# Part preparation in pieces over steps 1 to 15, one-column opening of the unit banks, first unit ahead of the logits

### What is the reference?

```
h = relu(layernorm(x))
H = h @ W.T                                      # attention layer
logits = w * leaky_relu((H@a_src)[src] + (H@a_dst)[dst])
ex = exp(logits - segment_max(logits, src)[src])
Z = segment_sum(H[dst] * (ex / segment_sum(ex, src)[src]), src)
x = x + elu(layernorm(where(has_edge, Z, H) + h))
h = relu(layernorm(x))                           # message layer
for each half of the edges (its own W1, b1, W2, b2):
    m = relu(concat(h[src], edge_attr, req) @ W1 + b1) @ W2 + b2
    h_half = segment_sum(m, dst)
x = x + relu(((1 + eps) * h + h_half0 + h_half1) @ Wu + bu)
```

### Which lines change?

- The preparation of parts two to four was done whole: masks and first slots in steps 1, 3 and 5, ranks and places with all fills in steps 2, 4 and 6, and the tables of all parts in step 7. It is now five pieces a part over steps 1 to 5, 6 to 10 and 11 to 15, with the tables in step 16. The fills are issued in four pieces a part, and the long fill of the rest is four shorter ones.
- The count groups, 4 a step in steps 1 to 6 and 8 after that, are now 7 and 6 a step; three of five have both one-hots made by VectorE. They stand in two or three places of a step.
- The banks of a unit are opened by a product of one column outside the data instead of one over all 390 columns; the closing product uses the same column.
- In a step the first unit stands ahead of the logits on VectorE and ahead of the transposition on TensorE; on ScalarE the weights follow the eviction of the second unit.

```diff
@@ -89,9 +89,12 @@
 CS = TS // CT
 QB = 4
 GB = 3
+RANKED = ((0, 3), (3, 7), (7, 10), (10, 13))
+FILLED = ((0, 7), (7, 14), (14, 20), (20, 26))
 CD = HALF // CT
 EB = 3
 ROWB = -(-QS * RR * RWA // RW)
+assert RANKED[-1][1] == NC // 2 and FILLED[-1][1] == NC and SLACK % len(FILLED) == 0 and NT // BC == 102
 assert TQ * NQ == NT and UQ * NQ == NU and SQ * NQ == STEPS and B == 2 * GD
 assert NG * G0 * P >= TQ * P + NC * (G0 * P - 1) - G0 * P + 1
 assert (TU - 1 + LAG) <= SQ + LAG - 1
@@ -150,9 +153,15 @@
 
 def counted_at(n):
 
-    first = sum(4 if k <= 6 else 8 for k in range(1, n))
-    many = 0 if n < 1 or n >= SQ else 4 if n <= 6 else 8
-    return [(g, g % 2 == 0 if n <= 6 else g % 4 != 0) for g in range(first, min(first + many, NT // BC))]
+    first = sum(7 if k <= 6 else 6 for k in range(1, n))
+    many = 0 if n < 1 or n >= SQ else 7 if n <= 6 else 6
+    return [(g, g % 5 < 3) for g in range(first, min(first + many, NT // BC))]
+
+
+def prepared_at(n):
+
+    q, k = divmod(n - 1, 1 + len(RANKED))
+    return (q + 1, k) if n >= 1 and q + 1 < NQ else (None, None)
 
 
 def build(nc, a, out, scr):
@@ -434,25 +443,26 @@
             sp.dma_start(winb, scr["base"][0:1, :].to_broadcast([P, NT // GT])).then_inc(s["winr"], 16)
             sp.dma_start(small[0:1, 48:252], scr["base"][1:2, :]).then_inc(s["winr"], 16)
 
-            def fill(q):
+            def fill(q, blocks):
 
                 h, w = (0, RWA) if q < QS else (1, RW)
                 sp.wait_ge(s["fl"], q + 1)
-                for k in range(NC):
+                for k in blocks:
                     v = sp.value_load(fillr[0:1, q, k:k + 1], min_val=0, max_val=2 * RR - G0 * P)
                     sp.dma_start(rec[h][bass.ds(v, G0 * P), :].rearrange("(t p) w -> p t w", p=P),
                                  fillrow[:, 0:w].rearrange("p (o w) -> p o w", o=1).to_broadcast([P, G0, w])
                                  ).then_inc(s_fill[q], 16)
 
-            def fill_rest(q):
-
+            def fill_rest(q, piece):
+
+                m = SLACK // len(FILLED)
                 h, w = (0, RWA) if q < QS else (1, RW)
                 v = sp.value_load(fillr[0:1, q, 32 + NB:32 + NB + 1], min_val=0, max_val=2 * RR - SLACK * P)
-                sp.dma_start(rec[h][bass.ds(v, SLACK * P), :].rearrange("(t p) w -> p t w", p=P),
-                             fillrow[:, 0:w].rearrange("p (o w) -> p o w", o=1).to_broadcast([P, SLACK, w])
+                sp.dma_start(rec[h][bass.ds(v + m * P * piece, m * P), :].rearrange("(t p) w -> p t w", p=P),
+                             fillrow[:, 0:w].rearrange("p (o w) -> p o w", o=1).to_broadcast([P, m, w])
                              ).then_inc(s["zps"], 16)
 
-            fill(0)
+            fill(0, range(NC))
             sp.wait_ge(s["bases"], 1)
             passes = sp.value_load(npass[0:1, 1:2], min_val=1, max_val=NPD)
 
@@ -475,7 +485,7 @@
                     for name, n in (("tabs", NQ), ("pos", NQ), ("cntw", 16), ("rels", 2)):
                         sp.wait_ge(s[name], n)
                 if i == 0:
-                    sp.wait_ge(s["zps"], 16 * (1 + NQ))
+                    sp.wait_ge(s["zps"], 16 * (1 + NQ * len(FILLED)))
                     for r in range(NR):
                         sp.wait_ge(s_sc[r], 16 * GD * scattered(q + 1, r))
                 if t >= ROWS:
@@ -500,7 +510,6 @@
                 sp.wait_ge(s_hst[k], 32 * len(range(k, ng_h, NHP)))
             window(0)
             window(1)
-            fill_rest(0)
             for n in range(LAST):
                 if turn_at(n + 1) is not None:
                     load_rows(turn_at(n + 1))
@@ -510,9 +519,12 @@
                         edge_columns(n + 1)
                     window(2 * n + 2)
                     window(2 * n + 3)
-                if n in (2, 4, 6):
-                    fill(n // 2)
-                    fill_rest(n // 2)
+                if n < len(FILLED):
+                    fill_rest(0, n)
+                q, k = prepared_at(n)
+                if k:
+                    fill(q, range(*FILLED[k - 1]))
+                    fill_rest(q, k - 1)
                 if n == SQ - 1:
                     sp.wait_ge(s["cntp"], 1)
                     sp.dma_start(scr["cnt"].rearrange("(k r) -> k r", r=R), mcnt).then_inc(s["cntw"], 16)
@@ -836,7 +848,7 @@
                     unit_out(2 * n)
                 if 2 * n < QU:
                     edges_out(2 * n)
-                for g, mine in counted_at(n):
+                for g, mine in counted_at(n)[0:4]:
                     if not mine:
                         count_group(g, n_a[0])
                         n_a[0] += 1
@@ -844,9 +856,14 @@
                     src_column(turn_at(n + 1))
                 if tb is not None:
                     factors(tb)
-                    weights(tb)
                 if n < STEPS:
                     unit_out(2 * n + 1)
+                for g, mine in counted_at(n)[4:]:
+                    if not mine:
+                        count_group(g, n_a[0])
+                        n_a[0] += 1
+                if tb is not None:
+                    weights(tb)
 
 
             act.wait_ge(s["xa"], 16)
@@ -959,9 +976,9 @@
                 pe.matmul(bank[2][0:1, 64:64 + NC], small[0:NC, 37:38], ident[0:NC, 0:NC], start=True, stop=True
                           ).then_inc(s["frp"], 1)
 
-            def ranks(q):
+            def ranks(q, pairs):
                 pe.wait_ge(s["sk"], q + 1)
-                for m in range(NC // 2):
+                for m in pairs:
                     n_ = NC // 2 * q + m
                     if n_ >= 3:
                         pe.wait_ge(s["mul"], n_ - 2)
@@ -990,7 +1007,7 @@
             pe.matmul(bank[1][0:1, 0:2 * D], wt[0:REQ, 2 * D + 2:2 * D + 3], wt[0:REQ, 3 * D:5 * D], start=True, stop=False)
             pe.matmul(bank[1][0:1, 0:2 * D], onesf[0:1, 0:1], wt[0:1, 5 * D:7 * D], start=False, stop=True
                       ).then_inc(s["wa"], 1)
-            ranks(0)
+            ranks(0, range(NC // 2))
 
             pe.wait_ge(s["wac"], 2)
 
@@ -1031,7 +1048,7 @@
                 elif u:
                     pe.wait_ge(s["ev"], 2 * u)
                 for b in range(2):
-                    pe.matmul(bank[b][:, 0:3 * HW], zrow[0:1, 0:P], zrow[0:1, 0:3 * HW], start=True, stop=False)
+                    pe.matmul(bank[b][:, 3 * HW:3 * HW + 1], zrow[0:1, 0:P], zrow[0:1, 0:1], start=True, stop=False)
                 with pe.Fori(0, passes) as kp:
                     pe.wait_ge(s_hw[r], (passes * (u // NR) + kp + 1) * 16)
                     pe.wait_ge(s_oh[r], passes * (u // NR) + kp + 1)
@@ -1040,7 +1057,7 @@
                                        hwin[r], start=False, stop=False)
                     mm.then_inc(s_use[r], 1)
                 for b in range(2):
-                    mm = pe.matmul(bank[b][:, 0:1], zrow[0:1, 0:P], zrow[0:1, 0:1], start=False, stop=True)
+                    mm = pe.matmul(bank[b][:, 3 * HW:3 * HW + 1], zrow[0:1, 0:P], zrow[0:1, 0:1], start=False, stop=True)
                 mm.then_inc(s["uc"], 1)
 
             def unit_edges(u):
@@ -1157,10 +1174,13 @@
                         spread(ta, c)
                     if c == 0 and n and 2 * n - 1 < QU:
                         unit_edges(2 * n - 1)
+                    if n < STEPS and c == 1:
+                        unit_rows(2 * n)
                     if tb is not None and c == 1:
                         transposed(tb)
-                    if n < STEPS and c == 1:
-                        unit_rows(2 * n)
+                    if c == 1 and n < SQ:
+                        for g, mine in counted_at(n - 1)[4:]:
+                            count_group(g, mine)
                     if td is not None and c >= 2:
                         products(td, c - 2)
                 for c in range(4):
@@ -1172,6 +1192,8 @@
                         src_terms(ta, c)
                 if 2 * n < QU:
                     unit_edges(2 * n)
+                for g, mine in counted_at(n)[0:2]:
+                    count_group(g, mine)
                 if td is not None:
                     products(td, 6)
                     products(td, 7)
@@ -1181,25 +1203,18 @@
                     unit_rows(2 * n + 1)
                 if tb is not None and tb % TU == TU - 1 and tb + 1 < NS:
                     maxima_before(tb // TU + 1)
-                if n == 1:
-                    column_counts(1)
-                if n == 2:
-                    ranks(1)
-                if n == 3:
-                    column_counts(2)
-                if n == 4:
-                    ranks(2)
-                if n == 5:
-                    column_counts(3)
-                if n == 6:
-                    ranks(3)
-                if n == 7:
+                q, k = prepared_at(n)
+                if k == 0:
+                    column_counts(q)
+                if k:
+                    ranks(q, range(*RANKED[k - 1]))
+                if n == SQ - 1:
```

(36 more changed lines are left out.)

### What does the profiler show before the change?

The page is one execution under the profiler, slowest core; times in us unless marked ns, Lnnn a source line. Parts: engine busy times, 40 slices in busy tenths (PEclk is TensorE's granted clock), DMA queues, the critical chain, the costliest instruction groups (busy, mean ns, idle before and its releaser), DMA issues. The chain is left out here.

```text
span 2593.3 us, 49552 instructions
## 1 busy us (share of the span) xinstructions
PE 2092.8 (81%) x14407; PEld 1694.3 (65%) x14407; DVE 1666.5 (64%) x4972; ACT 1043.1 (40%) x2340; POOL 1249.8 (48%) x1298
## 2 busy tenths in 40 slices
PE   4255657777999998898889998888845999999997
PEld 2133436665777766666667776666633889988997
DVE  7143556551466666667766667777785488878886
ACT  2132223444444434333343333333314355555553
POOL 1423324557655567555675552000022577777771
PEclk9555555555577766556665555666666799999999
DMA  7769562325655545444454343222112244444442
GB/s 201 170 141 231 147 162 71 98 99 167 175 155 158 160 136 145 111 112 117 115 146 112 111 111 86 51 68 68 35 33 69 74 118 118 123 125 123 124 120 53
DMA packets 349107, 307.27 MB, mean 118 GB/s; under 512 B 45622, under 2 KB 312710, under 8 KB 348846
## 3 DMA queue, kind: packets, MB, share of 16 engines
q1 hardware_dynamic: 299847, 192.76, 29.8%
q0 software_dynamic: 45696, 108.91, 13.9%
q10 hardware_dynamic: 3305, 2.44, 0.4%
HBM read 171.68 MB, written 132.32 MB: 117 GB/s over the span
## 5 line engine op out<-in xcount | busy, mean ns | idle before, releaser
L626 POOL DMA_INDIRECT scr_rec<-arena,posi x408 | 406.7, 997 | 441.1 <-ACT arena L748 211.6
L1150 PE MATMUL bank<-arena 128*125 128x129 f32 x2048 | 519.5, 407 | 13.7 <-DVE arena L1581 10.5
L629 POOL DMA_INDIRECT scr_rec<-arena,posi x408 | 391.9, 961 | 253.5 <-ACT arena L751 137.4
L667 POOL DMA_INDIRECT arena<-scr_PP,srcg x408 | 401.2, 983 | 180.8 <-issue 160.6
L1150 PEld LDWEIGHTS bank<-arena 128*125 128x125 f32 x2048 | 414.4, 286 | 47.6 <-DVE arena L1581 14.1
L1581 DVE TENSOR_SCALAR arena<-cst,arena 128x125 f32<-128x125 f32 x1024 | 300.1, 355 | 52.7 <-DVE arena L1513 31.9
L1599 DVE SCALAR_TENSOR_TENSOR zacc<-zacc,arena,bank 125x129 f32 x512 | 178.2, 348 | 224.5 <-PE bank L1150 137.2
L1566 DVE TENSOR_REDUCE arena<-bank 125x2 f32<-125x512 f32 x256 | 176.4, 689 | 57.2 <-PE bank L1121 51.4
L1052 PE MATMUL bank<-wt,eat 17*128 17x128 f32 x816 | 179.2, 397 | 36.0 <-ACT arena L751 36.0
L758 ACT COPY arena<-bank 128x384 f32<-128x384 f32 x136 | 58.6, 484 | 371.7 <-PE bank L1052 371.7
L817 ACT ACTIVATE arena<-arena 125x8 f32<-125x8 f32 x64 | 13.5, 210 | 447.2 <-DVE arena L1624 447.2
(11 more groups left out here) (312 smaller groups left out, 4069.6 us busy)
## 6 DMA issues: line engine op xcount, KB each, us to landing
arena<-scr_rec SPq DMA_DIRECT2D x32, 1064.0 KB
arena<-scr_rec SPq DMA_DIRECT2D x32, 1056.0 KB
arena<-scr_rec SPq DMA_DIRECT2D x64, 512.0 KB
arena<-scr_rec SPq DMA_DIRECT2D x68, 360.0 KB
scr_rec<-fillrow SPq DMA_DIRECT2D x52, 261.0 KB, 6.4
scr_rec<-fillrow SPq DMA_DIRECT2D x2, 6786.0 KB, 41.2
scr_rec<-arena,posi POOLq DMA_INDIRECT x816
scr_rec<-fillrow SPq DMA_DIRECT2D x52, 132.0 KB, 2.5
```

What stands on the lines that cost most here:

```text
L626: pool.indirect_dma_start(rec[0], bass.IndirectOffsetOnAxis(ap=posi[:, t:t + 1], axis=0), recr[u % NR][:, k, :], None).then_inc(s_sc[u % N ...
L629: pool.indirect_dma_start(recw, bass.IndirectOffsetOnAxis(ap=posi[:, t:t + 1], axis=0), recr[u % NR][:, k, 0:RW], None).then_inc(s_sc[u % ...
L667: pool.indirect_dma_start(g1[g % GB][:, D * k:D * (k + 1)], None, scr["PP"][0:TN, :], bass.IndirectOffsetOnAxis(ap=srcg[:, t - HALF:t - HA ...
L1150: mm = pe.matmul(o, prob[:, k, :], rows[t % ROWS][:, k, 0:D + 1], start=(k % 2 == 0), stop=(k % 2 == 1))
```

### What were the times without the change?

| what | before |
|---|---|
| time, median of 3 (range) | 2587.03 us (2577.33 to 2611.66) |
| profiled execution: its own time / its span | 2595.12 us / 2593.3 us |
| granted TensorE clock, mean of the span | 0.685 |
| TensorE busy | 2092.8 us (81%) |
| VectorE busy | 1666.5 us (64%) |
| GpSimd busy | 1249.8 us (48%) |
| ScalarE busy | 1043.1 us (40%) |

### Did it help?

Run time went down by 2.8%.

The changed kernel took 2530.26 us (median of 10 runs, 2507.37 to 2548.62) beside 2600.9 us for the kernel before (median of 10, 2577.33 to 2615.65; the 2587.03 us ahead of the prediction are the median of the first three of these): ratio 0.9719, 95% interval 0.9672 to 0.9767. The profiled execution took 2541.51 us, its span is 2539.7 us; before they were 2595.12 and 2593.3 us.

The account below looks back on a forecast made before the run. Waiting, with no engine full, was taken to bound the stretch up to 604 us; later TensorE, 91% busy, with the softmax chain and VectorE setting part of the step. 2587 - 100 - 40 = 2447 us, range 2375 to 2525.

Parts of the forecast that it names:

- 100 us up to step 17: Steps 0 to 16: spread preparation, cut fills and counts between unit stages take 411 us instead of 512, a gain of 100.
- about 23 us a step over 17 steps: Steps 0 to 16: each takes about 23 us once preparation is spread, 391 us before the tables are added.
- the surplus of the early steps, 137 us in all: Steps 0 to 7: about 17 us a step beyond the 21.9 us of later counting steps, claimed to be waiting.
- The 20 us for the tables: Step 16: the tables that move there add some 20 us to the 391 us, making 411 us.
- The second term, 40 us for the opening in the turn steps: 48 steps from 690 to 1576 us: one-column opening saves 1.4 us a step, 66 us at most, counted as 40.
- The rival that was named: Counting steps lengthen by the waits saved early, softmax's chain holds turn steps: about 2580 us; chance of same time 0.11.
- The nine steps of 197 us: Counting steps given as 9 to 16, same two units and eight count groups, 21.9 us each.

### Why was the prediction wrong in size and right in direction?

The forecast was 2447 us, a gain of 140 us: 100 us up to step 17 and 40 us in the steps with turns. The gain was 70.6 us by the medians and 53.6 us between the two traces, of which 42.5 us stand at step 17 and 45.0 us at step 20.

- **Main cause of the measured gain: the two long fills no longer stand ahead of the loads in SyncE's queue.** VectorE waited 50.96 us in step 1 and 18.92 us in step 4 for such loads, and no more after. With the fills alone cut and spread in the kernel before, step 17 started 44.1 us earlier, as much as with the whole change (42.5 us). With them put back whole in the changed kernel it started 10.7 us later than before. With the long fills whole but issued from ScalarE's queue in the kernel before it started 37.6 us earlier. The prediction named this wait but priced it together with the preparation in blocks.
- **The step that failed: "about 23 us a step over 17 steps".** The prediction took the surplus of the early steps, 137 us in all, for waiting that goes away once the preparation is spread. The 17 steps took 468.1 us; without the 22 us for the tables, which the prediction adds apart, that is 26.2 us each. The kernel with cut fills and the preparation still in blocks took 466.7 us for them. So the pieces were as dear as the blocks: the twelve steps that rank and place took 27.6 us in the mean and the three that make masks 24 to 27 us, and steps 8 to 15 took 45 us more than before. The multiplies that place waited 165.1 us for TensorE's ranks instead of 49.4 us. The one-column opening, worth 9.2 us by step 17 when it was put in alone, is in the 468.1 us; the pieces with the new counts and orders lost some 11 to 20 us, an estimate from 44.1 + 9.2 - 42.5 and from 10.7 + 9.2 us. The new counts were not run by themselves.
- **Why the pieces were not hidden: in the larger part their order on TensorE.** The ranks stood behind a count group that waited for ScalarE's squares and behind the second unit, so VectorE idled 12.75 us in such a step and its one-hots came last. With the ranks moved ahead of both, and nothing else changed, the twelve steps took 23.1 us in the mean and step 17 started 51.6 us earlier, at 508.0 us, near the 503 us that the forecast implies (92 us and 411 us). So the overlap that was forecast up to step 17 is there to be had; the kernel's order kept it away. That kernel took 2455.6 us, a ratio of 0.9642 to the kernel before (0.9566 to 0.9718). That this is near the forecast 2447 us is partly luck: 41.7 us of its trace's lead over the changed kernel come from later steps with the same instructions at a higher granted clock.
- **The 20 us for the tables were right:** step 16, which now holds them, took 42.5 us instead of 20.3 us.
- **The second term, 40 us for the opening in the turn steps, was too large.** The opening product did fall from 514 to 171 ns, close to the closing one's time. What that is worth differs between two kinds of turn steps, which the prediction took together by one busy share of 91%. In the turn steps of parts one and two TensorE is the bound: at a granted clock of 0.50 it is busy for 25.42 of 25.96 us, and with the opening alone such a step took 24.90 us, 1.1 of the 1.4 us that the prediction counts. But these are twelve steps, 22 to 33. In the turn steps of parts three and four, 20.5 us became 20.4 us with the opening alone and 20.2 us with the whole change, not 19.1 us. There TensorE stops at the transposition until VectorE's logits are there, 2.05 us in the step shown below, and the products stand behind it. Moving the first unit into that wait put its window ahead of the logits on VectorE. From the end of VectorE's last operation of the step before to the transposition it took 1.8 us before and 2.8 us after; from there to the first product 2.4 us before and 1.2 us after. This new order was not run by itself. The steps 20 to 67 took 916.8 us before, 904.3 us with the opening alone and 906.8 us with the whole change, at granted clocks of 0.62, 0.61 and 0.60, so these sums are not the opening's price either.
- **The rival that was named** (the pieces lengthen the counting steps by what they save early, and the turn steps are held by the softmax's chain: 2580 us) was right about most turn steps, though what the rows show there is the logits; whether the new place of the weights costs anything was not run. Of the counting steps it was half right: the pieces did lengthen them, but the fills' gain was beside that and stayed.
- The nine steps of 197 us, from which the prediction takes its 21.9 us, are steps 8 to 16 and not 9 to 16; the sum does not change.

The rows behind the turn step's chain are these, of TensorE in a turn step of parts three and four in the kernel before:

```profile
1091.13 0.30 PE L1110 MATMUL bank<-identb,arena 128*48 128x128 bf16 x1 [2.05 <-DVE arena L1562]
1091.36 0.83 PE L1034 MATMUL bank<-zrow 1*128 1x390 bf16 x2
...
1093.51 1.17 PE L1150 MATMUL bank<-arena 128*125 128x129 f32 x4
```

and of the changed kernel:

```profile
1047.13 0.20 PE L1051 MATMUL bank<-zrow 1*128 1x1 bf16 x2 [0.36 <-ACT arena L763]
...
1049.82 0.30 PE L1127 MATMUL bank<-identb,arena 128*48 128x128 bf16 x1 [1.08 <-DVE arena L1578]
...
1050.98 1.23 PE L1167 MATMUL bank<-arena 128*125 128x129 f32 x4 [0.25 <-DVE arena L1597]
```

The opening now goes into the wait for the logits, but the logits come later by the window that stands before them.

Of the 53.6 us between the spans of the two traces, 45 us are made by step 20; the medians lie 70.6 us apart. How much of the rest comes from shorter turn steps and how much from the granted clock is not settled.

### What carries over to other kernels?

A long transfer that nobody waits for can delay what is queued behind it by the same engine (here one of 6786 KB did, one of 3432 KB cost nothing): look in the queue's own timeline for the issue that follows it, and cut it or issue it from another queue before moving any work. Spreading a block of work over steps hides it only if, on every engine, the piece stands where that engine would otherwise wait; compare the idle time before the piece's consumers, in before and after. An engine's high busy share over a long stretch is no price for its work: take the share in single steps of each kind, at one clock. Where it was 98%, shortening TensorE's work by 1.4 us gave 1.1 us; where it waited 2 us for VectorE, it gave 0.1 us.

### What did the runs show of the hardware?

Equal steps took very different times by the granted clock of TensorE, and one execution differs from the next in this. These are windows of single steps, all with two units and one turn of part one or two. The kernel before:

```profile
827.33:844.85 17.52, 16.06 (x146) 13.17 (x146) 12.74 (x49) 9.32 (x26) 11.64 (x13) 0.90 0.68 185
844.85:870.81 25.96, 25.42 (x146) 20.13 (x146) 14.47 (x52) 9.42 (x26) 13.46 (x15) 0.50 0.46 136
```

The changed kernel, two such steps in a row:

```profile
786.36:806.16 19.80, 18.86 (x146) 15.86 (x146) 13.03 (x47) 9.44 (x26) 11.39 (x12) 0.67 0.56 164
806.16:831.32 25.16, 24.22 (x146) 20.12 (x146) 13.77 (x47) 9.44 (x26) 11.96 (x13) 0.50 0.44 130
```

The changed kernel with its fills put back whole, which runs the same instructions in these steps:

```profile
744.60:761.60 17.00, 15.52 (x145) 13.09 (x145) 13.09 (x48) 9.36 (x26) 11.87 (x13) 0.90 0.66 191
761.60:778.70 17.10, 15.60 (x146) 13.12 (x147) 12.88 (x47) 9.50 (x26) 11.62 (x13) 0.90 0.65 191
```

At 0.50, the 1.2 GHz level throughout, a step takes 25 to 26 us; at 0.90, mostly 2.4 GHz, 17 to 17.5 us. At 0.67 it takes 19.8 us. With the same instructions from step 20 on, steps 20 to 67 took 906.8 us in one trace and 854.9 us in another. That is as much as the whole early gain, and it is why the experiments were read by the starts of their steps up to 17 and not by their totals. What makes one execution keep the higher level in these steps is not shown.
